# Graph-convolution layers of a mixed kernel: a gather ring of 20 places instead of 16, converted counts in 2 places instead of 3

### What does this kernel compute?

```python
def _L1_gnn_ref(x, W, b, gamma, beta, edge_index):
    ...
    row, col, norm = _gcn_norm(edge_index, n, x.dtype)
    for i in range(N_LAYERS):                # 3
        h = x @ W[i]
        msg = h[row] * norm[:, None]         # 106,250 rows of 256
        h = jax.ops.segment_sum(msg, col, num_segments=n) + b[i]
        mu = jnp.mean(h, axis=-1, keepdims=True)
        var = jnp.mean((h - mu) ** 2, axis=-1, keepdims=True)
        h = (h - mu) * jax.lax.rsqrt(var + LN_EPS) * gamma[i] + beta[i]
        x = jax.nn.relu(h)
    return x
...
x = x + _L0_gnn_ref(_layernorm(x, axis=-1), src, dst, edge_weight, ...)
x = x + _L0_ffn_ref(...)
x = x + _L1_gnn_ref(_layernorm(x, axis=-1), ...)
x = x + _L1_ffn_ref(...)
```

### What was edited?

The ring of gathered tiles has 20 places instead of 16, and the converted counts 2 places instead of 3. As 20 is no multiple of 8, a gather asks for its place every Q = 4 tiles instead of every 8: the batch it waits for is the one that holds the last of the four tiles that it overwrites. `CV` also enters the order of ScalarE's program, which converts pieces up to `used(...) + CV`, and SyncE's, which loads them up to `used(...) + AB + CV - 1`.

```diff
-RG = 16
+RG = 20
...
-AB, CV = 4, 3
+AB, CV = 4, 2
...
                 for i in range(p.GT):
                     s, x = p.TD + i, i % RG
-                    if i % GB == 0 and i >= RG:
-                        g.wait_ge(r["s_mm"], ET + earlier(l)[1] + (i - RG) // GB + 1)
+                    if i % Q == 0 and i >= RG:
+                        g.wait_ge(r["s_mm"], ET + earlier(l)[1] + (i - RG + Q - 1) // GB + 1)
                     nc.gpsimd.indirect_dma_start(
                         out=d["rows"][:, x, :], out_offset=None, in_=tables[l - 1][:, :],
                         in_offset=bass.IndirectOffsetOnAxis(ap=c["step_src"][:, s:s + 1], axis=0)).then_inc(r["s_row"][x // Q], 16)
```

### What does the profiler show before the change?

How to read it: one execution, slowest core, us unless ns; L and a number is a source line. 1 busy time by engine, 2 the same in 40 slices (tenths; PEclk the granted TensorE clock), 3 DMA queues, 4 the chain that set the end, 5 groups by cost and what they waited for, 6 DMA issues and landing times. The chain is left out here.

```text
span 4337.9 us, 47652 instructions
## 1 busy us (share of the span) xinstructions
PE 3234.7 (75%) x15077; PEld 2481.2 (57%) x15077; DVE 1803.9 (42%) x5408; ACT 1448.9 (33%) x2748; POOL 2526.1 (58%) x2596
## 2 busy tenths in 40 slices
PE   1456556555557888899875699987888968999958
PEld 1344444444446777777764476655666645666647
DVE  5356566544363111111125243342333435777664
ACT  1233233333321222122125244443444534665520
POOL 5666666666642656665556566655666656666620
PEclk6677777777768999999987799988999979999978
DMA  6434343434303555555555355554444534555442
GB/s 178 116 112 125 113 120 113 119 114 121 107 23 121 176 173 176 176 176 172 177 183 180 110 146 150 150 155 115 135 135 141 165 110 139 158 159 157 144 175 101
DMA packets 395161, 609.32 MB, mean 140 GB/s; under 512 B 81375, under 2 KB 295046, under 8 KB 394134
## 3 DMA queue, kind: packets, MB, share of 16 engines
q0 software_dynamic: 115808, 279.40, 22.6%
q1 hardware_dynamic: 269542, 313.12, 22.3%
q10 hardware_dynamic: 9552, 13.63, 0.9%
HBM read 509.58 MB, written 96.33 MB: 140 GB/s over the span
## 5 line engine op out<-in xcount | busy, mean ns | idle before, releaser
L2849 POOL DMA_INDIRECT rows_h<-table,step_src x1138 | 1105.1, 971 | 685.1 <-issue 345.8
L2891 PE MATMUL bank_g<-rows_hl,counts_h 128*128 128x512 f32 x3773 | 1037.6, 419 | 108.3 <-ACT counts_h L3049 78.7
L926 POOL DMA_INDIRECT rows_r<-table,step_src x782 | 749.8, 959 | 387.0 <-issue 220.6
L2891 PEld LDWEIGHTS bank_g<-rows_hl,counts_h 128*128 128x128 f32 x3773 | 718.0, 193 | 311.8 <-ACT counts_h L3049 81.8
L951 PE MATMUL bank_r<-rows_r,hots_r 128*128 128x257 f32 x1564 | 482.2, 463 | 434.8 <-issue 187.1
L951 PEld LDWEIGHTS bank_r<-rows_r,hots_r 128*128 128x128 f32 x1564 | 345.4, 231 | 546.5 <-issue 260.3
L3049 ACT ACTIVATE counts_h<-piece_h 128x896 fp32r<-128x896 uint8 x539 | 497.9, 945 | 433.4 <-PE bank_g L2891 204.5
L1814 POOL DMA_INDIRECT kept_A<-one_d,place_d x424 | 417.7, 985 | 132.9 <-issue 128.2
L1941 PE MATMUL pY_e<-w_e,h_e 128*128 128x256 f32 x1680 | 407.2, 399 | 64.9 <-ACT h_e L1907 38.3
L962 DVE TENSOR_SCALAR hots_r<-lane,step_dst 128x128 f32<-128x128 f32 x782 | 208.8, 288 | 552.9 <-remote 293.1
L1907 ACT ACTIVATE h_e<-pH_e,prm_e 128x256 f32<-128x256 f32 (+1 forms) x456 | 181.6, 455 | 705.9 <-PE pH_e L1930 471.4
(11 more groups left out here) (393 smaller groups left out, 3814.4 us busy)
## 6 DMA issues: line engine op xcount, KB each, us to landing
w_e<-in_L_ffn_W SPq DMA_DIRECT2D x114, 1024.0 KB
piece_h<-kept_A SPq DMA_DIRECT2D x539, 112.0 KB
kept_A<-zero_r SPq DMA_DIRECT2D x189, 112.0 KB
rows_h<-table,step_src POOLq DMA_INDIRECT x1138
got_c<-y SPq DMA_DIRECT2D x14, 896.0 KB
kept_sw<-vec_g SPq DMA_DIRECT2D x49, 256.0 KB
rows_r<-table,step_src POOLq DMA_INDIRECT x782
table<-ACC SPq DMA_DIRECT2D x48, 256.0 KB
```

What stands on the lines that cost most here:

```text
L926: nc.gpsimd.indirect_dma_start(out=r["rows"][:, x, 0:D], out_offset=None, in_=r["table"][:, :], in_offset=bass.IndirectOffsetOnAxis(ap=c[" ...
L2849: nc.gpsimd.indirect_dma_start(out=d["rows"][:, x, :], out_offset=None, in_=tables[l - 1][:, :], in_offset=bass.IndirectOffsetOnAxis(ap=c[ ...
L2891: mm = pe.matmul(sums, d["counts"][:, n % CV, x % PC, :], both.both(t), start=(x == 0 and i >= RINGED[l]), stop=(x == NT - 1))
```

### What were the times without the change?

| | |
|---|---|
| median of 3 runs | 4357.81 us (4355.44 to 4358.93) |
| profiled execution, its own time | 4339.6 us |
| its span | 4337.9 us |
| mean granted TensorE clock | 0.859 |
| PE busy | 3234.7 us (75%) |
| PEld busy | 2481.2 us (57%) |
| POOL busy | 2526.1 us (58%) |
| DVE busy | 1803.9 us (42%) |
| ACT busy | 1448.9 us (33%) |
| first to last gather of the convolutions | 2375.1 to 4156.0 us |

### What was predicted before the run?

The prediction took TensorE to set the pace in each convolution's body. From 4358 us it took off 10 us for shorter layer ends and added 32 us for conversions, giving 4380 us, range 4345 to 4415 us.

### Faster or slower?

The kernel now needs 2.5% more time.

| | before | after |
|---|---|---|
| median | 4347.1 us (10 runs, 4328.49 to 4358.93) | 4453.18 us (10 runs, 4439.38 to 4475.43) |
| ratio, 95% interval | | 1.0247, 1.0222 to 1.0271 |
| profiled execution, span | 4337.9 us | 4466.7 us |
| first to last gather of the convolutions | 1780.9 us | 1889.9 us |
| TensorE's matmuls wait for converted counts (L2891 and L2890) | 84.9 us | 180.9 us |

The change made the kernel 2.5% slower, 106 us by the medians. The two spans differ by 128.8 us. The convolutions hold 109.0 us of that; 14.3 us lie ahead of them, in code that the change leaves alone (first gather at 2389.4 us, before at 2375.1), and 5.5 us behind. The execution profiled before (4339.6 us) is faster than its median and the one profiled after (4468.45 us) slower, so the profiles show more difference than the medians.

The account below looks back on a forecast made before the run.

Parts of the forecast that it names:

- The side: Whole kernel: slower by over 0.2%, chance 0.63; within 0.2% had 0.17, faster by over 0.2% had 0.2.
- The term of the conversions: TensorE's waits for converted counts: one piece less makes it stop about 2.8 us earlier; 32 us lost in all.
- TensorE sets the pace and that GpSimd's waits are harmless: Convolution bodies: TensorE busy 58.49 of 60 us; GpSimd's 137.7 us of waiting mostly there, longer lead not needed.
- if a third of the 40 waits grow by a whole piece: TensorE's 40 waits for converted counts, 81.8 us: 13 grow by 2.8 us each, 36 us.
- covered waits: TensorE's waits for counts that were just covered before: they come on top of the 36 us, no size given.
- filled with softmax work: End of layer 3: softmax work fills it, so the longer ring gains only 1 us there.
- waits that TensorE shares with ScalarE cost nothing: Conversions: where TensorE and ScalarE wait together, one piece less adds no time.
- The term of the ring: Layer ends, only gathered tiles left: four more places gain 4.5 us in layers 1 and 2 each, 1 in 3; 10 us.

### Why was the prediction wrong?

I forecast 4380 us, from 4345 to 4415, as a loss of 32 us in the conversions less a gain of 10 us at the ends of the layers. Measured were 4453.18 us, ratio 1.0247. The side was right, and for the reason that I gave; both terms of the sum were wrong. The term of the conversions was the larger miss: the counts in 2 places alone, with the ring untouched, took 4437.17 us against 4349.66, 88 us more where I had 32.

**The main cause.** TensorE's dense matmuls live on pieces of counts that ScalarE converts. With one place fewer for them, ScalarE's fixed program holds each conversion one piece later, so TensorE has one piece less in hand whenever ScalarE stands at another wait. The counts in 2 places alone cost 1.93% (1.64 to 2.22). The later order alone, with all three places kept, cost 1.64% (1.43 to 1.85). With the earlier order given back to layer 3 alone the cost fell to 0.52% (0.30 to 0.73). So about two thirds of the order's cost, 0.0112 of 0.0164, are made in layer 3, which took 639 us before, 696 with the later order and 645 with the earlier one given back.

**The step that TensorE sets the pace and that GpSimd's waits are harmless** held in part. The rise of those waits from 154.1 to 334.3 us says little about it: with the counts alone in 2 places they were 278.5 us already, since TensorE itself came later. But more lead was not merely useless, as is told below: a kernel in which GpSimd runs less far ahead is faster.

**The step "if a third of the 40 waits grow by a whole piece" failed.** It sized the loss by the waits that the profile before showed. Those 40 were waits of TensorE's weight loads; after the change there were 101. So at least 61 waits are new: the third piece had covered them wholly, and no row of a wait could show them. Waits of TensorE's matmuls for counts rose by 96 us (84.9 to 180.9) and its idle time in the convolutions by 72 us, where I had 32 us. I had named covered waits as something that comes on top and gave them no number. Layer 3 is the clearest: there TensorE's dense matmuls had waited only 12.7 us for counts, and with the change 60.8 us. Between two conversions ScalarE's program has there an exponential and a square root, with table loads of 1.28 us each, and waits for TensorE's transposed softmax weights or for VectorE, which prepares the exponential. In one place of the changed kernel 5.6 us passed between two conversions where TensorE uses a piece in about 2.8; 1.22 us of them were a wait for VectorE. That these are what makes layer 3 dear is read from the timeline; no run took one of them away. I read layer 3 only as "filled with softmax work" at its end, and never looked at ScalarE's program in its body.

On the table loads the Trainium skill, "ScalarE: Activation LUTs", section "What ACT_TABLE_LOAD costs", has about 1283 ns for the load, and the trace agrees (1.28 us). It adds a drain of about 1380 ns to every switch, 2.66 us in all, and here the trace differs: the square root begins 0.01 us after its load has ended, and the load 0.02 us after the exponential, so the switch costs 1.3 us in all.

**The step "waits that TensorE shares with ScalarE cost nothing" was too kind.** In layer 3 each wait can pass a delay on to the other: TensorE reaches the transposes only after dense matmuls that need earlier conversions, and ScalarE's next conversion lies behind its wait for the transposes. ScalarE's waits for the transposes rose from 38.5 to 100.9 us together with TensorE's waits for counts (12.7 to 60.8). With the earlier order back in layer 3 they are 37.9 and 11.4 us. That they fell together is shown; how much of the loss went this way is not.

**A term that I left out** is TensorE's busy time, which rose in the convolutions from 1506 to 1543 us for the same matmuls, 37 of the 109 us in the profiles. The forecast counted idle time alone. The granted clock of layer 3 went from 0.94 to 0.91; by estimate from these two, 562 us become 581, so the clock would account for about 19 of the 25 us that layer 3's busy time rose. It is not the whole: with the counts alone in 2 places layer 2 had a clock of 0.94 instead of 0.92, and TensorE was busy 474.8 instead of 471.9 us all the same. No run separates the two.

**The term of the ring had the wrong sign.** I had counted four places more as 4.5 us gained at the end of layers 1 and 2 each. At the end of layer 1 that was near the truth. TensorE's two last waits for gathered tiles (L2909) there were 6.21 and 4.40 us before, and in the changed kernel:

```profile
2941.19 1.07 PE L2909 MATMUL bank_g<-rows_h,hot_h 128*32 128x256 f32 x16 [2.84 <-issue]
2947.90 1.93 PE L2909 MATMUL bank_g<-rows_h,hot_h 128*32 128x256 f32 x12 [3.01 <-issue]
```

That is 4.8 us less, but not all by the ring: with the counts alone in 2 places and the ring of 16 they were

```profile
2939.96 1.93 PE L2909 MATMUL bank_g<-rows_h,hot_h 128*32 128x256 f32 x16 [6.26 <-issue]
2947.99 1.93 PE L2909 MATMUL bank_g<-rows_h,hot_h 128*32 128x256 f32 x12 [3.24 <-issue]
```

so the ring's own part was 3.7 us. In the whole a longer lead (the number of gathered tiles that GpSimd may be ahead of TensorE) did not pay. Gathers held to a lead of 12 tiles in 16 places took 0.9952 (0.9922 to 0.9981) of the time before, and a ring of 12 took 0.9951 (0.9934 to 0.9968). Both halves of the change together cost 0.5% more than the counts alone; their intervals meet at 1.0222, and the ring of 20 was never run with three places for the counts, so this part is less sure.

What makes the lead costly is open. With the lead of 12 TensorE waits longer for gathered tiles (about 140 instead of 59 us in all) and half as long for counts (about 40 instead of 79 us). Its idle time in the convolutions as a whole fell by 10 us, from 275 to 265, in the profiles of both kernels. The mean granted clock of their executions was higher too: 0.8647 (10 runs, ring of 12) against 0.8588 (13 runs of the kernel before beside them), and 0.8643 (7 runs, lead of 12 in 16 places) against 0.8606 (16 runs). By estimate, 0.4 to 0.7% of TensorE's 3235 busy us are 14 to 22 us, the size of the gain; whether the clock is a cause of it or goes with the other waits is not shown. A pause in which ScalarE catches up would fit, and so would fewer gathers in the way of piece loads and table stores; no run here tells these apart.

### What carries over to other kernels?

When a buffer is made shallower, do not size the loss by the waits that are already there: they are only what the buffer did not cover. Go through the program of the engine that fills it and find the longest stretch between two fills, in every stage, and compare it with what the reader uses up in that time. If a buffer's depth also sets where the fills stand in a fixed program, test the two apart. The Trainium skill, "Perfetto Trace Analysis", section "Optimization Strategy", says that bubbles which keep coming back can mean that there is too little room for the next tile; here three places with the later order cost 1.64% where two places cost 1.93%, so the order was the larger part, and the room at most the smaller one.

### What did the runs show of the hardware?

- More pauses went with more busy time for the same matmuls: with 101 instead of 40 waits of its weight loads for counts, TensorE's mean dense matmul went from 419 to 429 ns. The granted clock of layer 3 went from 0.94 to 0.91 with it, but in another layer the busy time rose while the clock did too (with the counts alone in 2 places, layer 2: 471.9 to 474.8 us, 0.92 to 0.94).
- A GpSimd that may run less far ahead made the kernel faster: a lead of 12 gathered tiles instead of 16 took 0.9952 of the time, though TensorE then waited more than twice as long for gathered tiles (135.9 instead of 59.2 us).
- A switch between the tables of the exponential and the square root cost ScalarE 1.3 us, nearly all of it the load of 1.28 us.
- With counts in 4 places instead of 3, both with a ring of 12, the waits for counts fell from 39.1 to 4.3 us and the time from 4328.55 to 4312.94 us, with intervals that overlap; the waits before gathered tiles rose by 28 us.
